# A four-layer graph network on one core: parametric activation for the attention's leaky rectifier, and all four heads' probabilities times values at once

## The chip, the cores and the metric

The kernel runs on one core of one Trainium2 chip. The metric is the device time of one execution in microseconds (us); lower is better. Engines are named as in the profile: PE (TensorE, matrix products), PEld (its weight loads), DVE (VectorE), ACT (ScalarE), POOL (GpSimd), SP (SyncE, which here only issues loads).

## What is computed

Eight graphs ("batches") of 1024 nodes with 128 features pass through four layers, each followed by a residual sum and a layer norm. The change is in the third layer, a graph attention with four heads of 32 features:

```
h = (x @ W_proj.T).reshape(B, N, 4, 32)
scores = s_left[:, :, None, :] + s_right[:, None, :, :] + adjacency[..., None] * we
scores = leaky_relu(scores, negative_slope=0.2)
scores = scores + (-9e15 * (adjacency <= 1e-5))[..., None]
attn = softmax(scores, axis=2)
agg = einsum('bijh,bjhd->bihd', attn, h).reshape(B, N, 128)
out = leaky_relu(x + agg + bias, negative_slope=0.5)
```

The other layers are an aggregation over the adjacency (layer 0), a convolution of 17 taps with a distance-weighted aggregation and gates (layer 1), and three hops over the adjacency (layer 3).

## The kernel before

The program is written for each engine by hand: every engine walks through the same list of steps (`in_order`) and takes those that it has a part in. Engines wait for each other by semaphores (`made`, `wait_full`, `may_fill`). An engine never goes past a step that waits.

The list is cut into cycles. `cycle(a, b, pa)` does the attention and the hops of batch b, and beside it, as filler, layers 0 and 1 of batch a = b + 1. So there are nine cycles: the first has no b, the last no a. Six of the nine (b = 0 to 5) are a hardware loop, `eng.Fori(0, B // 2 - 1)` with two cycles to a pass and three passes; in it the values that semaphores are waited for are computed in registers, outside it they are constants.

In a cycle, p runs from 1 to 17. Attention is cut into row tiles t of 128 rows (8 of them), and each tile into two pairs of heads g, so p = 2t + g. For one head (h) of one tile the steps are:

- `scores`: DVE makes z = adjacency term + right score and its row maximum in one instruction (L1314, 128x1024). ACT then makes relu(4(z + s_left)) into a buffer of its own (`relu`, L1004).
- `probs`: DVE makes the exponent's bias from the maximum in three small instructions (L1329, L1332, L1335, once a pair of heads), and adds z and the rectified part (L1344, 128x1024), since 5 lrelu(y) = y + relu(4y). ACT takes the exponential of 0.2 times that, with its row sum (L1011).
- `transpose`, at p + 1: PE transposes the 128x1024 probabilities in eight 128x128 blocks (L796); `to_sbuf`: ACT copies them from PSUM to the slot of that head in `pT`, four slots (L873).
- `attend`, at p + 2: PE multiplies probabilities by values for the two heads of the pair, 16 products of 32 output partitions each (L579, names R<-work,h). The trace has each as two MATMUL instructions, so 32 a pair.
- `to_turn`, `turn`, `turned`: ACT copies the tile's result, PE transposes it (L819), and DVE scales it and adds it to x (L1351 to L1367).

The last eight steps of a cycle (`start_attention`) run `scores` and `probs` of tile 0 of the next batch between the hops. `zbuf`, `relu` and `pT` are slices of one buffer, so the profile calls all of them "work". The order of the filler is given by a list of parts: adjacency transposes (p = 1, 2), the aggregate (p = 4, 5), the convolution (p = 8 to 11), and 16 units of the distance-weighted aggregation (p = 12 to 17).

Of the kernel before, what the change touches and what calls it, by code (L numbers as in the profile page):

```python
# [5 lines left out]
def gnn_stack_kernel(nc: bass.Bass, a, out: bass.AP):  # L6
# [16 lines left out]
    P = 128  # L23
# [69 lines left out]
    with ctx:  # L93
        def sb(name, shape, dt=f32):
            return ctx.enter_context(nc.sbuf_tensor(name, shape, dt))

        def sem(name):
# [57 lines left out]

        zbuf, relu, pT = work[:, 0:4, :], work[:, 4:6, :], work[:, 6:10, :]

# [22 lines left out]
        sl = sb("sl", [P, T, H])  # L180
        sl4 = sb("sl4", [P, T, H])
        zmax = sb("zmax", [P, T, H])
# [17 lines left out]
            "xn_made xn_hi_made xn_lo_made tanh_r tanh_z hid_made u_made v_made cand_made "  # L200
            "w_made w2_made o_made r1_made r1_nat h2_made sl_made sl4_made sr_made "
            "pad_made e_made z_made relu_made zr_made zsum leak eb p_made pT_made attT_made "
            "rs_inv att_scaled att_pre att_leak r2_made h3_made vk_made hop_read wh_made "
            "vk_hi_made vk_lo_made pT_used out_leak r3_made").split()
            + [f"ln{k}_{n}" for k in range(4) for n in ("stats", "mv", "eps", "pow", "neg", "rstd", "done")]}
# [9 lines left out]
               "g_lo_made": UNITS, "xn_made": 2, "xn_hi_made": 2, "xn_lo_made": 2,  # L215
               "sr_made": H, "pad_made": T, "e_made": T, "z_made": T * H, "relu_made": T * H,
               "zr_made": T * H, "zsum": 2 * T, "leak": 2 * T, "eb": 2 * T, "p_made": T * H,
               "pT_made": T * H, "attT_made": T, "att_scaled": T, "att_pre": T, "att_leak": T,
               "r2_made": T, "wh_made": 6, "vk_made": 2, "hop_read": 6, "vk_hi_made": 6,
               "vk_lo_made": 6, "rs_inv": T, "pT_used": T}  # L220

# [31 lines left out]
        ACT_START = ("t_hi_made", "h3_made", "pT_made", "sr_made", "x1T_hi")  # L253
        DVE_START = ("z_made", "zr_made", "hop_read", "g_lo_made", "r3_made")
        PE_START = ()
# [21 lines left out]
        def may_fill(eng, b, use):  # L277
            key, j = WHERE[use]
            for name, k in [READ_BY[USES[key][j - 1]]] if j else BEFORE[key]:
                value = count(name, b, k)  # L280
                if not isinstance(value, int) or value > 0:
                    eng.wait_ge(S[name], value)
            return slot[key[0]]
# [12 lines left out]
        def made(eng, name, b, k):  # L296

            eng.wait_ge(S[name], count(name, b, k))
# [8 lines left out]
        def in_order(eng, step, late):  # L307
# [122 lines left out]
            cycle(0, None, 0)  # L430
            with eng.Fori(0, B // 2 - 1) as i:
                cycle(i * 2 + 1, i * 2, 1)
                cycle(i * 2 + 2, i * 2 + 1, 0)
# [140 lines left out]
        def _(pe):  # L574
# [224 lines left out]
            def attend(b, pb, t, g):  # L799

                made(pe, "pT_made", b, H * t + 2 * g + 2)
                if t == 0 and g == 0:
                    both(b, "h2_made")
                if g == 0:
                    may_fill(pe, b, f"att{t}")
                q = slot["R0"]
                for j in range(T):
                    for h in (2 * g, 2 * g + 1):
                        last = mm(q[h * DH:(h + 1) * DH, 0:P], h2[:, j, h * DH:(h + 1) * DH],
                                  pT[:, h, col(j)], j == 0, j == T - 1)  # L810
                if g:
                    fill_done(last, f"att{t}")
                else:
                    last.then_inc(S["pT_used"], 1)

# [40 lines left out]
        def _(act):  # L856
# [117 lines left out]
            def project(a, pa):  # L974
                q = wait_full(act, a, "sl")
                copy(flat(sl[:, :, :]), q[:, 0:T * H], "sl_made")
                made(act, "sl_made", a, 1)
                copy(flat(sl4[:, :, :]), flat(sl[:, :, :]), "sl4_made", scale=4.0)

# [5 lines left out]
            def to_sbuf(b, pb, t, g, j):  # L985
                h = 2 * g + j
                i = t * H + h
                q = wait_full(act, b, f"pT{i}")
                if i == 0:
                    made(act, "r3_made", b, 0)  # L990
                if t and h < 2:
                    made(act, "pT_used", b, t)
                elif t:
                    wait_full(act, b, f"att{t - 1}")
                copy(pT[:, h, :], q[:, :], "pT_made")

            def scores(b, pb, t, g, j):
                h = 2 * g + j
                i = t * H + h
                if i == 0:  # L1000
                    made(act, "sl4_made", b, 1)
                made(act, "z_made", b, i + 1)
                made(act, "zr_made", b, max(i - 1, 0))
                act.activation(relu[:, h % 2, :], zbuf[:, h, :], ACT.Relu,  # L1004
                               bias=sl4[:, t, h:h + 1], scale=4.0).then_inc(S["relu_made"], 1)

            def probs(b, pb, t, g, j):
                h = 2 * g + j
                made(act, "eb", b, (t * H + h) // 2 + 1)
                made(act, "zr_made", b, t * H + h + 1)  # L1010
                act.activation(zbuf[:, h, :], zbuf[:, h, :], ACT.Exp, bias=ebias[:, t, h:h + 1],  # L1011
                               scale=SLOPE2, accum_out=rsum[:, t, h:h + 1])\
                    .then_inc(S["p_made"], 1)
# [33 lines left out]
        def _(dve):  # L1047
# [273 lines left out]
            def exp_bias(b, t, g):  # L1321


                if t == 0 and g == 0:
                    made(dve, "sl_made", b, 1)
                two = slice(2 * g, 2 * g + 2)
                done = 2 * t + g + 1
                made(dve, "z_made", b, 2 * done)
                dve.tensor_tensor(etmp[:, t, two], zmax[:, t, two], sl[:, t, two], add)\  # L1329
                    .then_inc(S["zsum"], 1)  # L1330
                made(dve, "zsum", b, done)
                dve.scalar_tensor_tensor(etmp[:, t, two], etmp[:, t, two], SLOPE2, etmp[:, t, two],  # L1332
                                         mul, mx).then_inc(S["leak"], 1)
                made(dve, "leak", b, done)
                dve.scalar_tensor_tensor(ebias[:, t, two], sl[:, t, two], SLOPE2, etmp[:, t, two],  # L1335
                                         mul, sub).then_inc(S["eb"], 1)

            def probs(b, pb, t, g, j):

                h = 2 * g + j  # L1340
                if h % 2 == 0:
                    exp_bias(b, t, h // 2)
                made(dve, "relu_made", b, t * H + h + 1)
                dve.tensor_tensor(zbuf[:, h, :], zbuf[:, h, :], relu[:, h % 2, :], add)\  # L1344
                    .then_inc(S["zr_made"], 1)

# [133 lines left out]
```

## Time and profile before

| | us |
|---|---|
| time, median of 3 runs (2256.33 to 2259.81) | 2257.39 |
| span of the profiled execution | 2266.9 |
| PE busy | 1739.3 |
| DVE busy | 1639.1 |
| ACT busy | 1287.8 |
| POOL busy | 151.9 |

The profiled execution has a span 9.5 us (0.4%) over the median; no time other than its span is given for it. Busy times are sums over the whole span; a matmul's end is modelled. One cycle with both a and b lasts about 263 us, so seven of them are most of the time.

### The profile page before, as it was taken

Reading aid. Unit: us, or ns where it says so; the run is one execution under the profiler, and the core shown is the slowest. Engines: PE = TensorE matmul, PEld = TensorE weight load, DVE = VectorE, ACT = ScalarE, POOL = GpSimd, SP = SyncE. Lnnn points to the kernel's source line nnn. Section 1 sums busy time; section 2 is a strip of 40 time slices with the busy share of each in tenths; the row PEclk is TensorE's granted clock in tenths of the full one; section 3 lists DMA queues with packets and bytes.
Section 4 is the critical chain, followed back from the end, with each engine's and each line's share of the span. In section 5 each row is a group of like instructions: output and inputs, shape, how many; then the busy total and the mean of one; then the engine's idle time right before and its main releaser. Section 6 shows DMA issues by size and latency. Waiting matters only on the chain. (4 is left out here: it accounts for less than half of the span.)

```text
span 2266.9 us, 43053 instructions
## 1 busy us (share of the span) xinstructions
PE 1739.3 (77%) x16627; PEld 1281.9 (57%) x16627; DVE 1639.1 (72%) x3279; ACT 1287.8 (57%) x1817; POOL 151.9 (7%) x168
## 2 busy tenths in 40 slices
PE   3585678887887778786888877877788867888755
PEld 2432565476555665466654765556654666547645
DVE  2254679777896678768797778967787687967962
ACT  2122667636683476726676366834767366744960
POOL 0000000001000100001000010001000010001201
PEclk8687799998899889998899989999899989999778
DMA  3100200102000110002001030002101020000100
GB/s 103 38 0 19 84 20 20 38 3 102 19 29 20 66 49 20 34 6 94 20 20 38 3 103 20 29 20 73 41 20 38 1 94 29 10 20 11 56 2 11
DMA packets 32441, 80.48 MB, mean 36 GB/s; under 512 B 4938, under 2 KB 14696, under 8 KB 32104
## 3 DMA queue, kind: packets, MB, share of 16 engines
q1 hardware_dynamic: 31080, 73.45, 9.7%
q0 software_dynamic: 1152, 4.19, 0.5%
q8 instruction: 137, 2.24, 0.4%
q14 instruction: 72, 0.59, 0.1%
HBM read 73.44 MB, written 4.19 MB: 34 GB/s over the span
## 5 line engine op out<-in xcount | busy, mean ns | idle before, releaser
L1011 ACT ACTIVATE work<-work,ebias 128x1024 f32<-128x1024 f32 x256 | 293.8, 1148 | 186.4 <-DVE work L1344 185.6
L796 PE MATMUL QB<-ident,work 128*128 128x128 f32 x2048 | 297.1, 298 | 30.1 <-ACT work L1011 25.2
L1344 DVE TENSOR_TENSOR work<-work 128x1024 f32<-128x1024 f32 x256 | 304.9, 1219 | 13.7 <-ACT work L1004 13.7
L1314 DVE CUSTOM_DVE_ANT_0 work<-escore,sr 128x1024 f32<-128x1024 f32 x256 | 306.4, 1221 | 7.6 <-ACT sr L873 4.0
L1004 ACT ACTIVATE work<-work,sl 128x1024 f32<-128x1024 f32 x256 | 286.8, 1145 | 39.9 <-DVE zmax L1314 39.9
L796 PEld LDWEIGHTS QB<-ident,work 128*128 128x128 f32 x2048 | 261.9, 155 | 65.5 <-issue 24.5
L579 PE MATMUL R<-work,h 128*32 128x128 f32 x4096 | 269.8, 289 | 31.1 <-DVE attn L1357 31.1
L579 PEld LDWEIGHTS R<-work,h 128*32 128x32 f32 x4096 | 231.0, 116 | 75.5 <-issue 66.7
L873 ACT ACTIVATE work<-QB 128x1024 f32<-128x1024 f32 x256 | 259.3, 1013 | 11.6 <-PE QB L796 9.3
L579 PE MATMUL R<-work,t_hi 128*128 128x128 f16 x2048 | 176.3, 221 | 5.1 <-DVE work L1100 5.1
L579 PE MATMUL R<-work,t_lo 128*128 128x128 f16 x1024 | 174.8, 221 | 0.0
L643 PE MATMUL QA<-ident,side 128*128 128x128 f32 x512 | 96.1, 349 | 97.5 <-DMA side<-in_adj 51.6
L579 PEld LDWEIGHTS R<-work,t_hi 128*128 128x128 f16 x2048 | 159.5, 98 | 8.9 <-issue 3.4
L1100 DVE TENSOR_TENSOR side<-side 128x512 f16<-128x512 f32 (+1 forms) x144 | 107.7, 748 | 62.9 <-ACT side L873 62.1
L539 POOL TENSOR_SCALAR rstd<-mv 128x8 f32<-128x8 f32 x32 | 8.5, 266 | 2079.4 <-DVE mv L1114 2079.4
L643 PEld LDWEIGHTS QA<-ident,side 128*128 128x128 f32 x512 | 76.9, 180 | 113.4 <-DVE t_lo L1097 70.1
L1097 DVE SCALAR_TENSOR_TENSOR t_lo<-QA,t_hi 128x512 f16<-128x512 f32 x128 | 85.2, 687 | 68.1 <-ACT t_hi L873 61.5
L873 ACT ACTIVATE t_hi<-QA 128x512 f16<-128x512 f32 x128 | 72.8, 600 | 93.9 <-PE QA L643 93.7
L579 PE MATMUL QA<-c_hi,w_hi 128*128 128x512 f16 x288 | 111.6, 387 | 13.8 <-DVE side L1205 13.8
L618 PE MATMUL QA<-ident,x 128*128 128x128 f32 x256 | 54.6, 384 | 82.6 <-DVE x L1125 38.3
L1408 DVE SCALAR_TENSOR_TENSOR work<-R,rinv,work 128x128 f32<-128x128 f32 x192 | 53.9, 343 | 80.6 <-PE R L579 80.6
L873 ACT ACTIVATE side<-side 128x512 f16<-128x512 f32 x128 | 80.4, 628 | 55.5 <-DVE side L1236 33.4
(209 smaller groups left out, 3732.7 us busy)
## 6 DMA issues: line engine op xcount, KB each, us to landing
side<-in_adj SPq DMA_DIRECT2D x64, 512.0 KB, 3.6
escore<-in_adj SPq DMA_DIRECT2D x64, 512.0 KB, 3.3
x<-in_x SPq DMA_DIRECT2D x8, 512.0 KB, 5.2
out<-x POOLq DMA_DIRECT2D x8, 512.0 KB, 5.2
work<-in_L_gnn_conv_w SPq DMA_DIRECT2D x1, 1088.0 KB
work<-in_L_gnn_w_ih SPq DMA_DIRECT2D x1, 384.0 KB
work<-in_L_gnn_w_hh SPq DMA_DIRECT2D x1, 192.0 KB
escore<-in_L_gnn_w_se SPq DMA_DIRECT2D x9, 1.5 KB
```

The lines of the kernel that those rows point to most:

```text
L579: return pe.matmul(o, lhsT, rhs, start=start, stop=stop)
L618: last = pe.transpose(q[:, col(t)], src[:, t, :], ident[:, :])
L643: last = pe.transpose(q[:, col(m)], adj_in[:, t % 2, col(4 * i + m)], ident[:, :])
L796: last = pe.transpose(q[:, col(j)], zbuf[:, h, col(j)], ident[:, :])
L873: act.activation(dst, src, ACT.Copy, scale=scale).then_inc(S[name], 1)
L1004: act.activation(relu[:, h % 2, :], zbuf[:, h, :], ACT.Relu, bias=sl4[:, t, h:h + 1], scale=4.0).then_inc(S["relu_made"], 1)
L1011: act.activation(zbuf[:, h, :], zbuf[:, h, :], ACT.Exp, bias=ebias[:, t, h:h + 1], scale=SLOPE2, accum_out=rsum[:, t, h:h + 1])\
L1097: dve.scalar_tensor_tensor(dst, src, scale, hi, mul, sub).then_inc(S[name], 1)
L1100: dve.tensor_tensor(dst, x, y, sub).then_inc(S[name], 1)
L1314: dve.tensor_tensor_reduce(out=zbuf[:, h, :], in0=e, in1=sr[:, h, :], scale=1.0, scalar=-3e38, op0=add, op1=mx, accum_out=zmax[:, t, h:h + ...
L1344: dve.tensor_tensor(zbuf[:, h, :], zbuf[:, h, :], relu[:, h % 2, :], add)\
L1408: ins = dve.scalar_tensor_tensor(vk[:, t, :], q[:, i * P:(i + 1) * P], rinv2[:, pb, t:t + 1], wh[:, t * P:(t + 1) * P], mul, add)
```

## The change

Four things differ.

1. ACT applies the leaky rectifier itself: `Prelu` with slope 0.2 and bias s_left, from `zbuf` into `zbuf`, in place of the rectifier into `relu`. DVE's sum of 128x1024 for each head is gone (256 in all), and the exponential waits for ACT's own result and the bias. Its scale is 1.
2. The bias is made in two small DVE instructions from the negated left score `nsl`, in place of three.
3. `attend` runs once a tile, at the p of the second pair, with 32 products whose heads go 0, 1, 2, 3 in turn. `pT` has six slots, taken in rotation; the two that are new are those that `relu` had.
4. The hardware loop is a Python loop: all nine cycles are written out, with constants for every wait.

```diff
-        zbuf, relu, pT = work[:, 0:4, :], work[:, 4:6, :], work[:, 6:10, :]
+        zbuf, pT = work[:, 0:4, :], work[:, 4:10, :]
+        TURNED = 6
...
-            with eng.Fori(0, B // 2 - 1) as i:
+            for i in range(B // 2 - 1):
...
             def attend(b, pb, t, g):
-                made(pe, "pT_made", b, H * t + 2 * g + 2)
-                if t == 0 and g == 0:
+                if g == 0:
+                    return
+                made(pe, "pT_made", b, H * t + H)
+                if t == 0:
                     both(b, "h2_made")
-                if g == 0:
-                    may_fill(pe, b, f"att{t}")
-                q = slot["R0"]
+                q = may_fill(pe, b, f"att{t}")
                 for j in range(T):
-                    for h in (2 * g, 2 * g + 1):
+                    for h in range(H):
                         last = mm(q[h * DH:(h + 1) * DH, 0:P], h2[:, j, h * DH:(h + 1) * DH],
-                                  pT[:, h, col(j)], j == 0, j == T - 1)
-                if g:
-                    fill_done(last, f"att{t}")
-                else:
-                    last.then_inc(S["pT_used"], 1)
+                                  pT[:, (t * H + h) % TURNED, col(j)], j == 0, j == T - 1)
+                fill_done(last, f"att{t}")
...
-                if t and h < 2:
-                    made(act, "pT_used", b, t)
-                elif t:
-                    wait_full(act, b, f"att{t - 1}")
-                copy(pT[:, h, :], q[:, :], "pT_made")
+                if i >= TURNED:
+                    wait_full(act, b, f"att{(i - TURNED) // H}")
+                copy(pT[:, i % TURNED, :], q[:, :], "pT_made")
...
-                act.activation(relu[:, h % 2, :], zbuf[:, h, :], ACT.Relu,
-                               bias=sl4[:, t, h:h + 1], scale=4.0).then_inc(S["relu_made"], 1)
+                act.activation(zbuf[:, h, :], zbuf[:, h, :], ACT.Prelu,
+                               bias=sl[:, t, h:h + 1], scale=1.0, alpha=SLOPE2)\
+                    .then_inc(S["leaky_made"], 1)
...
-                made(dve, "relu_made", b, t * H + h + 1)
-                dve.tensor_tensor(zbuf[:, h, :], zbuf[:, h, :], relu[:, h % 2, :], add)\
-                    .then_inc(S["zr_made"], 1)
```

The next rows are PE's in the last cycle, before: QB0 and QB1 are the two PSUM slots of the transposed probabilities, R0 that of the attention's result, h2 the values.

```order
L579 MATMUL R0<-work,h2 32x128 [waits att_scaled,pT_made]
L579 MATMUL R0<-work,h2 32x128 x15
L796 MATMUL QB0<-ident,work 128x128 [waits pT_made,p_made]
L796 MATMUL QB0<-ident,work 128x128 x7
L796 MATMUL QB1<-ident,work 128x128 [waits pT_made,p_made]
L796 MATMUL QB1<-ident,work 128x128 x7
L579 MATMUL R0<-work,h2 32x128 [waits pT_made]
L579 MATMUL R0<-work,h2 32x128 x15
L819 MATMUL R0<-ident,attT 128x128 [waits attT_made]
```

And the same place of the changed kernel:

```order
L797 MATMUL QB0<-ident,work 128x128 [waits pT_made,p_made]
L797 MATMUL QB0<-ident,work 128x128 x7
L797 MATMUL QB1<-ident,work 128x128 [waits pT_made,p_made]
L797 MATMUL QB1<-ident,work 128x128 x7
L580 MATMUL R0<-work,h2 32x128 [waits att_scaled,pT_made]
L580 MATMUL R0<-work,h2 32x128 x31
L817 MATMUL R0<-ident,attT 128x128 [waits attT_made]
```

The first pair's 16 products have moved behind the transposes of the next pair of heads, and with them the wait for DVE (att_scaled), which now stands one p later.

DVE in the last cycle, before, from the end of `turned` to the next tile's scores (ISA is the instruction of L1314):

```order
L1367 TENSOR_TENSOR x<-x,attn 128x128 [waits att_leak]
L1329 TENSOR_TENSOR etmp<-zmax,sl 128x2 [waits z_made]
L1332 SCALAR_TENSOR_TENSOR etmp<-etmp 128x2 [waits zsum]
L1335 SCALAR_TENSOR_TENSOR ebias<-sl,etmp 128x2 [waits leak]
L1344 TENSOR_TENSOR work<-work 128x1024 [waits relu_made] x2
```

And changed:

```order
L1357 TENSOR_TENSOR x<-x,attn 128x128 [waits att_leak]
L1325 TENSOR_TENSOR etmp<-nsl,zmax 128x2 [waits z_made]
L1328 SCALAR_TENSOR_TENSOR ebias<-etmp 128x2 [waits zsum]
L1310 ISA work,zmax<-escore,sr 128x1024 [waits e_made,filled_QB0_att]
```

Both sums and one small instruction are gone, and with them DVE's wait for ACT (relu_made). ACT has the same instructions in the same order as before, one table load at the start included; only what they wait for differs.

## Rows read from the trace of the kernel before

**Rows 1.** The page's head: span, and each engine's busy time.

```profile
span 2266.9 us, 43053 instructions
PE 1739.3 (77%) x16627; PEld 1281.9 (57%) x16627; DVE 1639.1 (72%) x3279; ACT 1287.8 (57%) x1817; POOL 151.9 (7%) x168
```

**Rows 2.** Groups by line: count, busy us, mean ns, idle before, its releaser.

```profile
L1344 DVE TENSOR_TENSOR work<-work 128x1024 f32<-128x1024 f32 x256 | 304.9, 1219 | 13.7 <-ACT work L1004 13.7
L1011 ACT ACTIVATE work<-work,ebias 128x1024 f32<-128x1024 f32 x256 | 293.8, 1148 | 186.4 <-DVE work L1344 185.6 <-issue 0.5
L1004 ACT ACTIVATE work<-work,sl 128x1024 f32<-128x1024 f32 x256 | 286.8, 1145 | 39.9 <-DVE zmax L1314 39.9
L1332 DVE SCALAR_TENSOR_TENSOR etmp<-etmp 128x2 f32<-128x2 f32 x128 | 20.7, 162 | 4.7
```

**Rows 3.** Who waited for whom: us in total, times, longest us.

```profile
ACT work L1011 <- DVE work L1344: 185.6, 86, 5.0
PE R L579 <- DVE attn L1357: 31.1, 20, 2.8
```

**Rows 4.** Busy us by stage, of the cycle with b = 3 and the last.

```profile
core 0: us, PE busy (x) PEld busy (x) DVE busy (x) ACT busy (x) POOL busy (x), PEclk, DMA share, GB/s
1041.00:1102.00 61.00, 45.08 (x514) 41.87 (x514) 45.95 (x96) 40.20 (x55) 9.94 (x12) 0.85 0.27 87
1102.00:1131.00 29.00, 20.66 (x148) 13.98 (x150) 21.10 (x39) 20.85 (x30) 3.48 (x4) 0.82 0.06 19
1131.00:1166.00 35.00, 33.69 (x261) 20.75 (x257) 32.75 (x52) 23.09 (x32) 0.00 (x0) 1.00 0.09 31
1166.00:1211.00 45.00, 35.73 (x281) 21.13 (x279) 40.71 (x72) 39.69 (x60) 0.00 (x0) 0.92 0.07 24
1211.00:1305.00 94.00, 76.52 (x878) 59.31 (x877) 63.26 (x157) 36.29 (x51) 4.09 (x6) 0.96 0.05 18
2114.00:2188.00 74.00, 55.29 (x560) 46.54 (x562) 66.39 (x131) 68.75 (x93) 0.00 (x0) 0.84 0.09 29
```

**Rows 5.** ACT in order of time: start us, us, what, idle before and releaser.

```profile
1.20 1.28 ACT L863 ACT_TABLE_LOAD   x1 [1.20 <-PEq L1468]
...
1069.73 1.15 ACT L1011 ACTIVATE work<-work,ebias 128x1024 f32<-128x1024 f32 x1 [1.52 <-DVE work L1344]
...
2128.93 0.26 ACT L873 ACTIVATE attT<-R 128x128 f32<-128x128 f32 x1
...
2142.36 0.26 ACT L873 ACTIVATE attT<-R 128x128 f32<-128x128 f32 x1
```

**Rows 6.** DVE in order of time, around a hop's end and the loop's jump.

```profile
1298.21 1.12 DVE L1408 SCALAR_TENSOR_TENSOR work<-R,rinv,work 128x128 f32<-128x128 f32 x4
...
1303.80 0.64 DVE L1114 BATCH_NORM_AGGREGATE mv<-stats 128x2 f32<-128x6 f32 x8 [0.15 <-DVE stats L1110]
1307.41 1.29 DVE L1097 SCALAR_TENSOR_TENSOR t_lo<-QA,t_hi 128x512 f16<-128x512 f32 x2 [2.97 <-issue]
```

**Rows 7.** PE in order of time: a transpose, one pair's products, a hop's end, two pairs.

```profile
1148.20 1.04 PE L796 MATMUL QB<-ident,work 128*128 128x128 f32 x8
...
1151.34 1.94 PE L579 MATMUL R<-work,h 128*32 128x128 f32 x32 [0.81 <-DVE attn L1357]
...
1296.33 0.22 PE L579 MATMUL R<-work,t_lo 128*128 128x128 f16 x1
...
2185.22 3.29 PE L579 MATMUL R<-work,h 128*32 128x128 f32 x64
```

**Rows 8.** Tile R in two stretches of 0.2 us of those 64: records in flight.

```profile
2185.80:2186.00 0.20, 0.20 (x8) 0.20 (x4) 0.00 (x0) 0.00 (x0) 1.00 0.00 0
2186.60:2186.80 0.20, 0.20 (x14) 0.20 (x12) 0.00 (x0) 0.00 (x0) 1.00 0.00 0
```

**Rows 9.** POOL in order of time: the last norm of the cycles b = 0, 5 and 6.

```profile
512.62 0.24 POOL L539 TENSOR_SCALAR rstd<-mv 128x8 f32<-128x8 f32 x1 [43.06 <-DVE mv L1114]
...
1829.41 0.24 POOL L539 TENSOR_SCALAR rstd<-mv 128x8 f32<-128x8 f32 x1 [43.17 <-DVE mv L1114]
...
2089.58 1.01 POOL L539 TENSOR_SCALAR rstd<-mv 128x8 f32<-128x8 f32 x1 [43.05 <-DVE mv L1114]
```

**Rows 10.** Line 431 on PE's sequencer: the loop's branch, ns min/median/max.

```profile
L431 PEldq COMPARE_BRANCH  x3: 82/3392/3557, 766.4 to 1820.3; - x3
```

More of the change, by code:

```diff
@@ L180, in gnn_stack_kernel @@
         sl = sb("sl", [P, T, H])
-        sl4 = sb("sl4", [P, T, H])
+        nsl = sb("nsl", [P, T, H])
         zmax = sb("zmax", [P, T, H])
@@ L200, in gnn_stack_kernel @@
             "xn_made xn_hi_made xn_lo_made tanh_r tanh_z hid_made u_made v_made cand_made "
-            "w_made w2_made o_made r1_made r1_nat h2_made sl_made sl4_made sr_made "
-            "pad_made e_made z_made relu_made zr_made zsum leak eb p_made pT_made attT_made "
+            "w_made w2_made o_made r1_made r1_nat h2_made sl_made nsl_made sr_made "
+            "pad_made e_made z_made leaky_made zsum eb p_made pT_made attT_made "
             "rs_inv att_scaled att_pre att_leak r2_made h3_made vk_made hop_read wh_made "
-            "vk_hi_made vk_lo_made pT_used out_leak r3_made").split()
+            "vk_hi_made vk_lo_made out_leak r3_made").split()
             + [f"ln{k}_{n}" for k in range(4) for n in ("stats", "mv", "eps", "pow", "neg", "rstd", "done")]}
@@ L215, in gnn_stack_kernel @@
                "g_lo_made": UNITS, "xn_made": 2, "xn_hi_made": 2, "xn_lo_made": 2,
-               "sr_made": H, "pad_made": T, "e_made": T, "z_made": T * H, "relu_made": T * H,
-               "zr_made": T * H, "zsum": 2 * T, "leak": 2 * T, "eb": 2 * T, "p_made": T * H,
+               "sr_made": H, "pad_made": T, "e_made": T, "z_made": T * H, "leaky_made": T * H,
+               "zsum": 2 * T, "eb": 2 * T, "p_made": T * H,
                "pT_made": T * H, "attT_made": T, "att_scaled": T, "att_pre": T, "att_leak": T,
                "r2_made": T, "wh_made": 6, "vk_made": 2, "hop_read": 6, "vk_hi_made": 6,
-               "vk_lo_made": 6, "rs_inv": T, "pT_used": T}
+               "vk_lo_made": 6, "rs_inv": T}
         READ_BY = {"x0T": ("x0T_lo", 1), "y": ("y_lo_made", 1), "l0_0": ("rs_made", 1),
@@ L253, in gnn_stack_kernel @@
         ACT_START = ("t_hi_made", "h3_made", "pT_made", "sr_made", "x1T_hi")
-        DVE_START = ("z_made", "zr_made", "hop_read", "g_lo_made", "r3_made")
+        DVE_START = ("z_made", "hop_read", "g_lo_made", "r3_made")
         PE_START = ()
@@ L977, in project @@
                 made(act, "sl_made", a, 1)
-                copy(flat(sl4[:, :, :]), flat(sl[:, :, :]), "sl4_made", scale=4.0)
+                copy(flat(nsl[:, :, :]), flat(sl[:, :, :]), "nsl_made", scale=-1.0)
             def s_right(a, pa):
@@ L1000, in scores @@
                 if i == 0:
-                    made(act, "sl4_made", b, 1)
+                    made(act, "nsl_made", b, 1)
                 made(act, "z_made", b, i + 1)
-                made(act, "zr_made", b, max(i - 1, 0))
-                act.activation(relu[:, h % 2, :], zbuf[:, h, :], ACT.Relu,
-                               bias=sl4[:, t, h:h + 1], scale=4.0).then_inc(S["relu_made"], 1)
+                act.activation(zbuf[:, h, :], zbuf[:, h, :], ACT.Prelu,
+                               bias=sl[:, t, h:h + 1], scale=1.0, alpha=SLOPE2)\
+                    .then_inc(S["leaky_made"], 1)
             def probs(b, pb, t, g, j):
@@ L1009, in probs @@
                 made(act, "eb", b, (t * H + h) // 2 + 1)
-                made(act, "zr_made", b, t * H + h + 1)
+                made(act, "leaky_made", b, t * H + h + 1)
                 act.activation(zbuf[:, h, :], zbuf[:, h, :], ACT.Exp, bias=ebias[:, t, h:h + 1],
-                               scale=SLOPE2, accum_out=rsum[:, t, h:h + 1])\
+                               scale=1.0, accum_out=rsum[:, t, h:h + 1])\
                     .then_inc(S["p_made"], 1)
@@ L1324, in exp_bias @@
                 if t == 0 and g == 0:
-                    made(dve, "sl_made", b, 1)
+                    made(dve, "nsl_made", b, 1)
                 two = slice(2 * g, 2 * g + 2)
@@ L1328, in exp_bias @@
                 made(dve, "z_made", b, 2 * done)
-                dve.tensor_tensor(etmp[:, t, two], zmax[:, t, two], sl[:, t, two], add)\
+                dve.tensor_tensor(etmp[:, t, two], nsl[:, t, two], zmax[:, t, two], sub)\
                     .then_inc(S["zsum"], 1)
                 made(dve, "zsum", b, done)
[L1332 to L1336, printed above, removed]
+                dve.scalar_tensor_tensor(ebias[:, t, two], etmp[:, t, two], SLOPE2, etmp[:, t, two],
+                                         mul, ALU.min).then_inc(S["eb"], 1)
             def probs(b, pb, t, g, j):
```

## The prediction

> **What bounds the kernel now.** I read the page's head first [rows 1]: PE is busy 77% of the span, DVE 72%, ACT 57%, so no engine is full, and what a removed instruction is worth depends on the stage it stands in. The groups by line [rows 2] then show what the change takes: 256 sums on DVE of 1219 ns, and on ACT an exponential that sat idle 185.6 us behind them. The table of waits [rows 3] says the same, and adds 31.1 us in which PE, at a pair's products, waited for DVE to have read the previous tile's result. Last come the busy times by stage of one steady cycle, 1041 to 1305 us [rows 4]. The reader should see five different limits in them:
>
> - A, 1041 to 1102 (adjacency, aggregate): 61 us, no engine over 46. Chains of waits.
> - B, 1102 to 1131 (norm, start of layer 1): 29 us, each engine about 21. Chains again.
> - C, 1131 to 1166 (convolution): PE 33.7 of 35. PE sets the pace.
> - D, 1166 to 1211 (the units): DVE 40.7 and ACT 39.7 of 45. These two, in turns.
> - E, 1211 to 1305 (last units, gates, hops): 94 us, PE 76.5; attention is only at its ends.
>
> In the last cycle there is no filler. From one tile to the next it takes 2142.36 - 2128.93 = 13.43 us [rows 5], and in 74 us DVE is busy 66.4, ACT 68.8 [rows 4].
>
> **The work that goes.** Sums: 32 a batch at 1219 ns, 39 us of DVE, a little less where two follow each other. One small instruction of 162 ns [rows 2] a pair of heads: 16 x 0.16 = 2.6 us. Together about 40 us of DVE in the 264 of a cycle, where it is busy 203.8 [rows 4]. On ACT one 128x1024 instruction replaces another of the same shape. No row shows Prelu. Its nearest rows are the rectifier, 1145 ns, and the exponential, 1148 ns, two functions with the same shape and the same time [rows 2]; I take 1145 and keep, for the range, the upper bound of two passes (2290).
>
> **Products of four heads.** One pair's 32 matmuls take 1.94 us [rows 7]. A transpose of eight blocks takes 1.04, less a tail of about 0.2 that is about 107 ns for 128 columns of f32; 32 of these one after another would be 3.4 us, so a pair already runs two streams side by side. Would four heads in turn run four? The trace has a place where they do: at the very end two pairs stand back to back, and their 64 take 3.29 us, not 2 x 1.94 = 3.88 [rows 7]. Within them a stretch with one pair has 8 matmuls and 4 weight loads in flight in 0.2 us, the stretch where the second pair joins has 14 and 12 [rows 8]. So I take four streams: 64 x 107 / 4 = 1.7 us and a tail of 0.3, 2.0 a tile in place of 3.88. That is 1.9 x 8 = 15 us of PE a batch. The other bound is no gain but the second start and end, about 0.2 a tile. The Trainium skill ("TensorE: Matmul & The Clock Gate", "Measured speedup vs the span model") has three column tiles at 2.38 times one, not three times. By that rate four streams would take about 0.4 us a tile longer than I take, and the total would be some 10 us later, since only stages C and A turn PE's time into time. The row of 14 in flight covers only the overlap of two pairs and cannot refute it.
>
> The wait of PE for att_scaled moves one p later, where DVE's `turned` is long done, so I count the 31.1 us [rows 3] as gone where PE sets the pace. Behind it stand filler matmuls. A new wait could be ACT's copy into a rotating slot, which needs `attend` of tile (i - 6) // 4. PE issues that `attend` one p before the transposes which the same copy waits for anyway, so it adds nothing.
>
> **What each stage gives back, a batch.**
>
> - A, 4 us. At 1069.73 the exponential starts 1.52 us late behind a sum, and the copy and product of the next aggregate stand behind it [rows 5]: about 1.3. Two to three pairs' products lie in the aggregate, which PE sets: 2. The adjacency's loads give 0 to 1.
> - B, 2 us. The chain norm, ACT, transposes, ACT, DVE has no sum in it, only ACT's order. Bounds 0 and 4 (four sums).
> - C, 5 us. PE loses three pairs (the row at 1151.34 is one of them, 5.8 in all) and gets half as many tiles of 2.0, so 2.9; the wait before a pair (0.81 in [rows 7]) 0.8; and most of 1.3 idle [rows 4].
> - D, 4.5 us. DVE falls by the sums of about three tiles, 12 of them, 14 us, and ACT is next with its unchanged 39.7 of 45. That is the floor; I take 40.5.
> - E, 2.5 us. The last hop ends on PE at 1296.55 [rows 7], DVE reads it at 1298.21 [rows 6], right behind a pair of sums: 1.6. The rest is the pair of products in the last units.
>
> Together 18 us, over seven batches 126.
>
> **The last cycle.** DVE loses four sums and two small instructions a tile, 5 us, and ACT is left to set the pace. Its own work is 68.75 / 74 of 13.43, 12.5 us; with a few short starts I take 12.7. So 0.7 a tile, 5 us for seven and a half tiles; the 64 products at the end go from 3.29 to 2.0 [rows 7], 1.3; the first cycle's four sums give about 2. Together 8.
>
> **The loop.** After a jump back, DVE's first instruction came 2.97 us late with nothing to wait for [rows 6], and PE's branch took 3.4 and 3.56 us where it jumped, 0.08 where it fell through [rows 10]. Two jumps, 6 us. Beside that, the cycle outside the loop lasts 2089.58 - 1829.41 = 260.2 us, the five before it (1829.41 - 512.62) / 5 = 263.4 [rows 9]; six such cycles are 19 us, the jumps included. The cycle outside may owe some of it to something else, so the bounds are 6 and 19; I take 18, since its steps are the same.
>
> **The sum.** 126 + 8 + 18 = 152 us from the profiled span of 2266.9 is 2115; that span is 0.4% over the median of the runs shown. In the same ratio the median of 2257.4 becomes 2105. A change under 0.2% (4.5 us) could not be told from none here.
>
> **Rivals.**
>
> 1. *The coupling was worth more than its stages show: 2045.* Each engine runs in order, so a wait that I count as part of a chain may be an echo of the 185.6 us. For it: the 40 us that DVE loses are far more than my 18, and PE's work in a cycle is 211.7 us [rows 4], 197 after the change. At 86% busy, where it is at 80% now, a cycle would last 229, 35 less, and the whole 7 x 35 + 26 = 271 less. Half way between my 18 and that is 26.5 a batch: 186 + 26 = 212, or 2055 of span, 2046 of time. Against: PE's idle time in A, B and E hangs on norms, gates and loads that have no attention in them. Chance 0.20.
> 2. *PE's streams or ACT give less: 2175.* If four heads run no faster than two and two, C loses 3 and A 2; if ACT, once the next bound in D, stays at its 88%, D gives 1. Then about 8 a batch, 56 + 6 + 18 = 80, so 2177. For it: D has two engines near 90%. Against: rows 8. Chance 0.20.
> 3. *Slower, by Prelu on ACT: 2295.* If it takes x us more than the rectifier, D pays 12x and A to C about 8x in each batch, 20x against the 18 won; from x = 0.9 the batches lose. At two passes, x = 1.145: 5 a batch, 35, the last cycle 30 heads x 1.145 less 5, 29, the loop -18: about +46, and with the rest 2295. Against: two functions with one time. Another way to the same side are table loads. The one in the trace takes 1.28 us [rows 5]; if Prelu shared no table with the exponential, 32 more a batch would be 41 us on ACT. The Trainium skill ("ScalarE activation tables: per-element evaluation and per-set limits", "What a function is on this engine") has two functions of different sets one load apart. The changed program has one load in all. Chance of both 0.05.
> 4. *No change:* everything hidden behind chains, and the unrolled code pays for fetching what the loop saved. The cycles outside the loop already run so, and faster. Chance 0.02.
>
> **How the numbers follow.** The forecast, 2105 with 2070 to 2145 as its own range, has 0.53. Range for all: 2040 to 2172, which takes in most of rivals 1 and 2 and leaves out rival 3, the far part of 1 and the end of 2. Faster 0.93, within 0.2% 0.02, slower 0.05.
>
> **What would show it.** Right: Prelu at 1145 ns, the exponential's idle time under 40 us; 64 products at 2.0 us with 16 or more in flight; the steady cycle at 242 to 247 us; C near 30; D near 40.5 with ACT over 95% busy; no idle "issue" of 3 us near the former jumps. Wrong: an exponential that now waits for its bias because DVE's order puts `probs` behind a filler that waits; ACT's copies waiting for `attend`; products of four heads still at 3.3 us or more; the clock of PE lower in C than the 1.00 that it has now, because of new gaps.

## The result and the profile after

The changed kernel takes 2152.24 us (median of 4 runs, 2151.36 to 2157.27), the kernel before beside it 2258.6 (4 runs). The ratio is 0.9542, 95% interval 0.9523 to 0.956: 106 us less, where 152 were forecast. In a later series the same two kernels gave 0.9494 (0.9477 to 0.951), since before took 2266.2 there and the changed kernel 2152.24 again. So the ratio of this pair moves by half a per cent between series (the three later ones ran on three chips), and kernels are compared below with those run beside them wherever the difference is small.

The page's head answers [rows 1]:

```profile
span 2150.4 us, 40616 instructions
PE 1627.0 (76%) x16627; PEld 1188.3 (55%) x16627; DVE 1335.9 (62%) x2895; ACT 1282.1 (60%) x1817; POOL 144.3 (7%) x168
```

The groups by line answer [rows 2]. The sum and one small instruction are gone, Prelu takes the rectifier's time to the nanosecond or so, the products of the four heads take about half of what the pairs took, and the exponential is still idle for 76 us, behind its bias now. The last row is the products' group of the kernel before:

```profile
L797 PE MATMUL QB<-ident,work 128*128 128x128 f32 x2048 | 312.7, 307 | 72.9 <-ACT work L1007 68.8 <-ACT work L871 3.2
L1007 ACT ACTIVATE work<-work,ebias 128x1024 f32<-128x1024 f32 x256 | 293.6, 1147 | 76.4 <-DVE ebias L1328 75.5
L999 ACT ACTIVATE work<-work,sl 128x1024 f32<-128x1024 f32 x256 | 285.7, 1144 | 26.6 <-DVE zmax L1310 26.6
L580 PE MATMUL R<-work,h 128*32 128x128 f32 x4096 | 140.1, 295 | 1.1 <-ACT work L871 1.1
...
L579 PE MATMUL R<-work,h 128*32 128x128 f32 x4096 | 269.8, 289 | 31.1 <-DVE attn L1357 31.1
```

For the busy times by stage the bounds are the same instructions in both traces: the norm that ends a cycle, the norm behind the aggregate, DVE's sum for the distances (`s_sum`), its first instruction on the finished convolution (`conv2`), its product in the twelfth of the 16 units, and the next cycle's norm. So B and C are 24 and 40 us here, not the 29 and 35 of [rows 4]. First the kernel before, the cycle b = 3, stages A to E; then the changed kernel, and as its last row 74 us of the last cycle.

```profile
1041.41:1101.83 60.42, 45.08 (x514) 41.87 (x514) 45.37 (x92) 40.20 (x55) 9.76 (x12) 0.86 0.27 88
1101.83:1125.98 24.15, 17.98 (x119) 12.21 (x119) 16.58 (x26) 18.79 (x28) 3.65 (x4) 0.79 0.07 23
1125.98:1165.59 39.61, 35.96 (x281) 22.11 (x282) 37.02 (x64) 24.74 (x32) 0.00 (x0) 1.00 0.08 27
1165.59:1210.91 45.32, 36.05 (x285) 21.54 (x283) 41.03 (x71) 40.01 (x62) 0.00 (x0) 0.92 0.07 24
1210.91:1304.64 93.73, 76.61 (x878) 59.31 (x877) 63.35 (x158) 36.38 (x51) 3.81 (x5) 0.96 0.05 17
```

```profile
991.28:1047.29 56.01, 42.13 (x514) 39.35 (x514) 35.77 (x80) 40.21 (x55) 9.77 (x12) 0.83 0.28 95
1047.29:1071.37 24.08, 14.95 (x119) 9.73 (x119) 11.72 (x22) 18.89 (x28) 3.58 (x4) 0.79 0.07 22
1071.37:1104.70 33.33, 31.80 (x281) 18.86 (x282) 27.58 (x51) 24.28 (x32) 0.00 (x0) 1.00 0.09 33
1104.70:1147.12 42.42, 32.22 (x285) 18.36 (x283) 31.59 (x59) 39.71 (x62) 0.00 (x0) 0.92 0.07 26
1147.12:1237.18 90.06, 73.40 (x878) 56.90 (x877) 58.95 (x153) 36.17 (x51) 3.81 (x4) 0.97 0.05 19
1999.00:2073.00 74.00, 50.04 (x567) 41.15 (x565) 39.82 (x94) 66.81 (x91) 0.00 (x0) 0.77 0.07 23
```

In this cycle A gives back 4.4 us, B 0.1, C 6.3, D 2.9, E 3.7, together 17.3. It is one of the better cycles. POOL's last norm, at 491.28 and 1974.10 after and at 512.62 and 2089.58 before [rows 9], gives the mean of six: (2089.58 - 512.62 - 1974.10 + 491.28) / 6 = 15.7 us a cycle. The first part, up to that norm, is 21.3 us shorter. The last cycle, from one such norm to the last one, hardly changes, 162.57 us after 163.62:

```profile
491.28 0.24 POOL L540 TENSOR_SCALAR rstd<-mv 128x8 f32<-128x8 f32 x1 [40.79 <-DVE mv L1110]
...
1974.10 1.01 POOL L540 TENSOR_SCALAR rstd<-mv 128x8 f32<-128x8 f32 x1 [41.50 <-DVE mv L1110]
...
2136.67 0.25 POOL L540 TENSOR_SCALAR rstd<-mv 128x8 f32<-128x8 f32 x1 [57.42 <-DVE mv L1110]
```

PE in order of time in the last cycle shows why. One tile in the middle of it, and then the products of the last tile:

```profile
2025.62 1.05 PE L797 MATMUL QB<-ident,work 128*128 128x128 f32 x8
2027.43 1.09 PE L797 MATMUL QB<-ident,work 128*128 128x128 f32 x8 [0.76 <-ACT work L1007]
2031.55 4.01 PE L797 MATMUL QB<-ident,work 128*128 128x128 f32 x16 [3.03 <-ACT work L1007]
2035.49 3.05 PE L580 MATMUL R<-work,h 128*32 128x128 f32 x64
...
2070.42 1.95 PE L580 MATMUL R<-work,h 128*32 128x128 f32 x64 [1.11 <-ACT work L871]
```

The 64 products take 1.95 us where PE is at its full level, as forecast (2.0). In the middle of the cycle they take 3.05: PE stands still for 3.03 us in each tile, and the 16 transposes behind that gap take 4.01 us, where the two groups of 8 ahead of it take 1.05 and 1.09. From one attT row to the next it is still 13.46 us (13.43 in [rows 5]), though DVE has fallen from 66.4 busy of 74 to 39.8. In those 74 us ACT waited for PE's products:

```profile
ACT attT L871 <- PE R L580: 6.6, 6, 2.1
```

In the 74 us of before it waited for DVE's sums instead, 3.5 us, and not for these products.

### The profile page after: what moved, and what is told of

It reads as the page before. It is cut to its first block and busy times, and to the rows that moved or that the text cites. A ratio compares the mean times of both kernels' runs of the same rounds, so it can differ in the third digit from the quotient of the medians.

```text
span 2150.4 us, 40616 instructions
## 1 busy us (share of the span) xinstructions
PE 1627.0 (76%) x16627; PEld 1188.3 (55%) x16627; DVE 1335.9 (62%) x2895; ACT 1282.1 (60%) x1817; POOL 144.3 (7%) x168
## 5 line engine op out<-in xcount | busy, mean ns | idle before, releaser
L797 PE MATMUL QB<-ident,work 128*128 128x128 f32 x2048 | 312.7, 307 | 72.9 <-ACT work L1007 68.8
L1007 ACT ACTIVATE work<-work,ebias 128x1024 f32<-128x1024 f32 x256 | 293.6, 1147 | 76.4 <-DVE ebias L1328 75.5
L797 PEld LDWEIGHTS QB<-ident,work 128*128 128x128 f32 x2048 | 274.9, 161 | 111.4 <-ACT work L1007 83.9
L999 ACT ACTIVATE work<-work,sl 128x1024 f32<-128x1024 f32 x256 | 285.7, 1144 | 26.6 <-DVE zmax L1310 26.6
L644 PE MATMUL QA<-ident,side 128*128 128x128 f32 x512 | 101.9, 364 | 85.3 <-DMA side<-in_adj 47.7
L580 PE MATMUL R<-work,h 128*32 128x128 f32 x4096 | 140.1, 295 | 1.1 <-ACT work L871 1.1
L644 PEld LDWEIGHTS QA<-ident,side 128*128 128x128 f32 x512 | 82.9, 190 | 100.4 <-DMA side<-in_adj 55.3
L580 PEld LDWEIGHTS R<-work,h 128*32 128x32 f32 x4096 | 120.6, 119 | 24.6 <-issue 18.3
L580 PE MATMUL QA<-t_hi,ident 128*128 128x512 f16 x128 | 52.3, 408 | 81.4 <-DVE side L1232 52.8
L619 PE MATMUL QA<-ident,x 128*128 128x128 f32 x256 | 49.2, 355 | 83.9 <-DVE x L1121 33.5
L580 PE MATMUL QA<-c_lo,w_hi 128*128 128x512 f16 x288 | 111.2, 386 | 0.0
```

The source lines that it names most:

```text
L580: return pe.matmul(o, lhsT, rhs, start=start, stop=stop)
L619: last = pe.transpose(q[:, col(t)], src[:, t, :], ident[:, :])
L644: last = pe.transpose(q[:, col(m)], adj_in[:, t % 2, col(4 * i + m)], ident[:, :])
L797: last = pe.transpose(q[:, col(j)], zbuf[:, h, col(j)], ident[:, :])
L999: act.activation(zbuf[:, h, :], zbuf[:, h, :], ACT.Prelu, bias=sl[:, t, h:h + 1], scale=1.0, alpha=SLOPE2)\
```

## The experiments

Ratios are to the kernel before, run beside each; "less than before" is worked out from the ratio, and the medians give 0 to 3 us more; "cycle" is the mean of the six from the norm that ends b = 0 to that of b = 6 and "last cycle" the stretch behind it, both from the one trace of each kernel.

**Which part gives what.** Three kernels, each with the loop written out.

```diff
-            with eng.Fori(0, B // 2 - 1) as i:
+            for i in range(B // 2 - 1):
```

> The kernel before with only its loop over pairs of batches written out seven cycles long. Theory (the forecast's term): the two jumps a pair cost some 3 us each and the cycles inside a loop lose a little more to waits whose target is worked out in a register, so 18 us go (6 to 19 by the two bounds): 2240, and the 3-us gaps before the first operation of each pair are gone. Rival: engines other than the one that ends last stood at the jump, and the path hardly did: 2250 or more (under 8 us).

```diff
 # written out, and the Prelu, nsl and bias lines of the change; attend, pT and pT_used as before
+                act.activation(zbuf[:, h, :], zbuf[:, h, :], ACT.Prelu, ...
-        zbuf, relu, pT = work[:, 0:4, :], work[:, 4:6, :], work[:, 6:10, :]
+        zbuf, pT = work[:, 0:4, :], work[:, 6:10, :]
```

> Written out, with the parametric activation and the bias in two operations, but the probabilities times values still in pairs of heads and from four slots. Theory: VectorE loses one addition of 1.2 us a head, but what bounds the shared stretches is TensorE, so this is the smaller half: 15 to 35 us under the kernel that is only written out, 2205 to 2225. Rival: the wait of the exponential for VectorE (185.6 us of idle before) was the path, and this edit alone takes it away: 50 us or more under the written-out kernel, 2190 or less.

```diff
 # written out, and attend and to_sbuf of the change; rectifier, sum and bias as before
+        zbuf, pT = work[:, 0:4, :], work[:, 5:10, :]
+        relu = work[:, 4, :].bitcast(f16).rearrange("p (k n) -> p k n", k=2)
+        TURNED = 5
```

> Written out, with the products of all four heads in turn once a row tile, but the rectifier as before: ScalarE's fourfold Relu and VectorE's addition. The Relu's result is kept in 16 bits, so that both of its buffers fit in one slot, and the turned probabilities have five slots. Theory: TensorE's 270 us of these products halve, and this is the larger half of the gain, 40 to 65 us under the written-out kernel: 2175 to 2200. Rival: the time that TensorE gains is lost in waiting for VectorE, which still has the additions: under 25 us, 2215 or more; and if the last cycle pays for the later products, it becomes longer than the 163.6 us of before.

| kernel | ratio (95%) | less than before, us | cycle, us | last cycle, us |
|---|---|---|---|---|
| before | 1 | | 262.8 | 163.6 |
| written out | 0.9977 (0.9964 to 0.999) | 5 | 260.4 | 162.7 |
| and Prelu | 0.9773 (0.9757 to 0.979) | 51 | 255.4 | 156.6 |
| and four heads | 0.9936 (0.9917 to 0.9955) | 14 | 259.5 | 166.7 |
| the whole change | 0.9542 (0.9523 to 0.956) | 103 | 247.1 | 162.6 |

The loop gave 5 us (2 to 8 by the interval), not 18: the rival was right. With the loop in the program DVE has two gaps of some 3 us with nothing to wait for, the one in [rows 6] and this one, 6.2 us together; written out it has none over 1.7. This row is in order of time on DVE of the kernel before:

```profile
778.57 1.29 DVE L1097 SCALAR_TENSOR_TENSOR t_lo<-QA,t_hi 128x512 f16<-128x512 f32 x2 [3.20 <-issue]
```

Prelu alone gave 46, more than expected and less than its rival said. Four heads alone gave 9, its rival's side. But on top of Prelu the four heads gave 52, and on top of the four heads Prelu gave 89. The two don't add: 46 + 9 is 55, and together they give 98. The whole change was run in another series than the other three, which can make some 11 us of difference and not 43; the cycles say the same, 5.0 and 0.9 less alone and 13.3 together. The groups of the kernel with four heads alone show why. (The rectifier's result is 16 bits wide in it, to leave room for a fifth slot; it takes 1143 ns and the sum 1219, as before.) Its products take 143 us where two pairs took 261 to 271, and PE spends most of the time won waiting for the exponential, 100 us (25 in the kernel before), which itself waits 191 us for DVE's sum. The transposes also take longer, 319 us and not 297, at a granted clock of 0.87 over the run (0.90 in the kernel written out):

```profile
L1008 ACT ACTIVATE work<-work,ebias 128x1024 f32<-128x1024 f32 x256 | 293.6, 1147 | 191.4 <-DVE work L1341 191.3
L798 PE MATMUL QB<-ident,work 128*128 128x128 f32 x2048 | 318.8, 311 | 105.7 <-ACT work L1008 100.2
L581 PE MATMUL R<-work,h 128*32 128x128 f32 x4096 | 142.9, 299 | 1.1 <-ACT work L872 1.1
```

**DVE's time or the chain.** First five slots for six, as the control, then the same with an idle sum on DVE.

```diff
+        zbuf, pT = work[:, 0:4, :], work[:, 5:10, :]
+        TURNED = 5
```

> The changed kernel with five slots for the turned probabilities instead of six. Theory: the copy that a sixth slot would free stands on ScalarE behind the copy of the attended tile, which waits for the same products anyway, so the sixth slot is worth nothing: within 4 us of 2152. Rival: the slots set how far the copies run ahead of the products: 5 to 25 us slower, 2157 to 2177.

```diff
                 if h % 2 == 0:
                     exp_bias(b, t, h // 2)
+                made(dve, "spare", b, max(t * H + h - 1, 0))
+                dve.tensor_tensor(by_tile(spare[:, h % 2, :]), id8, id8, add)\
+                    .then_inc(S["spare"], 1)
```

> The same with five slots, and on VectorE one idle addition of 1024 columns a head where the rectifier's addition stood (the identity plus itself into an unused half slot), which no other engine waits for. It puts back VectorE's busy time and leaves out the step between the activation and the exponential. Theory: what the parametric activation gave beside the products of all four heads is VectorE's time, so it is lost again: 2215 to 2245, and the exponential waits more than 150 us for its bias. Rival: it was the chain from engine to engine that cost, and VectorE has room: 2175 or less.

Five slots: 0.9525 (0.9504 to 0.9546), cycle 246.3: the sixth slot is worth nothing that can be measured. With the idle sum: 0.9754 (0.9735 to 0.9774), cycle 254.3, last cycle 164.1, and the exponential waits 98 us, between what theory and rival said. The idle sum costs 52 us, against 89 between the kernel with four heads alone and the whole change. So some six tenths of what Prelu gives beside the four heads is VectorE's time (8.0 of 12.4 us by the cycles). The rest, by subtraction, goes with the step from engine to engine; this difference also holds the third small instruction. The idle sums, by their group, cost what the real ones did:

```profile
L1340 DVE TENSOR_TENSOR work<-ident 128x1024 f16<-128x1024 f32 x256 | 304.7, 1218 | 0.0
L1008 ACT ACTIVATE work<-work,ebias 128x1024 f32<-128x1024 f32 x256 | 293.7, 1148 | 100.3 <-DVE ebias L1329 98.4
```

**The order of the 64 products.**

```diff
-                for j in range(T):
-                    for h in range(H):
+                for j, h in [(j, 2 * k + i) for k in range(2) for j in range(T) for i in range(2)]:
```

> The changed kernel with one thing moved: within the one step a row tile, the 64 products are issued as 8 row tiles of heads 0 and 1 in turn and then 8 of heads 2 and 3. Theory: how many column groups work beside each other is set by the order in which TensorE gets the products, so two at a time run again, these products take some 270 us instead of 140, and about half of the 8 us a cycle that they gave beside the parametric activation is lost or more: 2180 to 2215. Rival: with all 64 issued in one piece the weight loads run far enough ahead for the groups to overlap in any order: within 5 us of 2152.

0.9788 (0.9761 to 0.9814), with medians of 2221 against 2265 us: the theory was right, the order decides. The group is at 228.3 us and not the 270 of the theory, between the 140 of four in turn and the 271 of separate pairs; that some overlap remains where the two pairs meet, as in [rows 8], would explain it. The cycle is 255.5, the same as with Prelu and separate pairs (255.4): there the one step a tile gives nothing, the four streams give all. The last cycle is 175.4 us long. A gap in it, the transposes and the products behind it, and then the products of its last tile, 3.29 us where four in turn took 1.95 in the same place:

```profile
2085.37 4.01 PE L797 MATMUL QB<-ident,work 128*128 128x128 f32 x16 [3.02 <-ACT work L1006]
2089.31 4.22 PE L580 MATMUL R<-work,h 128*32 128x128 f32 x64
...
2142.56 3.29 PE L580 MATMUL R<-work,h 128*32 128x128 f32 x64 [1.11 <-ACT work L870]
```

Four in turn are, by tile R in the changed kernel's last tile, 16 matmuls in flight in 0.2 us (8 and 14 in [rows 8]):

```profile
2070.60:2070.80 0.20, 0.20 (x16) 0.20 (x12) 0.00 (x0) 0.00 (x0) 1.00 0.00 0
2071.00:2071.20 0.20, 0.20 (x16) 0.20 (x10) 0.00 (x0) 0.00 (x0) 1.00 0.00 0
```

**The exponential's wait.**

```diff
 # DVE, in scores, behind the second score of a pair, and no longer in probs
+                if h % 2:
+                    exp_bias(b, t, h // 2)
```

> The changed kernel, with the bias of the exponential worked out on VectorE right behind the second score of its pair, ahead of the work that waits for TensorE. Theory: the 76 us for which the exponential waits for its bias are partly on the path (the transposes wait 69 us for the exponential), so 8 to 25 us go: 2127 to 2144, and the wait on the bias falls under 20 us. Rival: the exponential is early enough wherever the cycle is bound by something else; the wait shrinks, and the time stays within 4 us of the changed kernel's 2152.

Both were wrong: 0.9599 (0.9583 to 0.9614), 13 us slower than the changed kernel by the ratios. That is hardly more than what differs between series, but its cycle is 249.1, where six traces with the changed kernel's cycles, one of them with five slots, have 246.3 to 247.5. The wait did go, all of it, and nothing was gained. So either the 76 us were no part of the path, or the same bias made earlier costs as much elsewhere. Where the cost lies stays open: in one cycle, between its first two norms, ACT's copy of the attended tile waited 7.7 us for PE (3.4 in the changed kernel) and a norm's transposes 6.9 us for ACT (2.4), in the waits of that stretch:

```profile
ACT attT L871 <- PE R L580: 7.7, 4, 3.5
...
PE QA L619 <- ACT x L888: 6.9, 1, 6.9
```

**The last cycle.** Three kernels change it alone.

```diff
+                    if a is None:
+                        at("attend", p - 2)
                     at("transpose", p - 1, 0)
```

> The changed kernel, but in the last cycle, where no other batch runs beside the attention, TensorE gets a tile's 64 products ahead of the next tile's first 16 transposes instead of behind them. Theory: ScalarE's copy of the attended tile waits there for products that stand behind the transposes, 0.7 to 1 us a tile; with the products first the last cycle shortens from 162.6 us to 156 to 159, and the time to 2146 to 2149. Rival: the transposes then come late by as much, the tile period of 13.46 us stays, and the time is within 1.5 us of 2152.

```diff
 # PE's attend; a pair for g = 0 and for g = 1 in the last cycle, fill_done behind the second
+                paired = b == B - 1
+                    for h in (2 * g, 2 * g + 1) if paired else range(H):
```

> The changed kernel, but in the last cycle the products are issued in pairs of heads as before, each pair one step earlier. Theory: the last cycle lost its gain because TensorE stands still for 3 us in each tile and then works at its lower level; in pairs no gap is over 1.5 us, so the granted clock of the attention there is 0.95 and not 0.76, the last cycle takes 156 to 158 us and not 162.6, and the time is 0.2 to 0.35% under the changed kernel run beside it. Rival: the six slots or the later order hold it at 162, and nothing changes.

```diff
                     at("turn", turning)
+                    if a is None and p % 2 == 0:
+                        step("spare", b, pb)
 # on PE: 8 x mm(q[:, half(0)], w_hi[:, 2, :], four tiles of w_hi, True, True)
```

> The changed kernel, and in the last cycle alone TensorE gets 8 idle products of 512 columns once a tile, in the gap of 3.02 us in which it waits for the exponential. Nobody reads them. Theory: the lower level of the clock, not the place of the products, costs the last cycle its gain. With the gap filled the 16 transposes behind it take about 2.1 us and not 4.01, the 64 products about 2.0, and the last cycle falls to 156 to 158.5 us: 0.2 to 0.3% less time. Rival: the products stand behind 16 transposes whatever the clock, and the copy waits for them: 161 us or more, or longer by the added work.

> The changed kernel, unchanged, as the measure for the two kernels that alter its last cycle: 0.954 of the time of before, and again 162 to 163 us in the last cycle at a granted clock below 0.8 in its attention.

The windows of each kernel over the last cycle's attention, up to its first norm, in this order: the changed kernel again, products first, in pairs, kept busy; then the kernel before, the one only written out, and the one with Prelu and separate pairs. The column behind POOL is PE's clock.

```profile
1975.49:2079.32 103.83, 66.71 (x750) 54.67 (x749) 61.44 (x152) 90.55 (x122) 14.59 (x11) 0.75 0.10 31
```

```profile
1977.29:2086.45 109.16, 59.40 (x754) 50.52 (x752) 60.86 (x152) 90.53 (x122) 14.50 (x12) 0.84 0.09 30
```

```profile
1976.34:2075.95 99.61, 67.64 (x755) 56.66 (x753) 61.35 (x152) 90.12 (x122) 14.40 (x11) 0.93 0.11 33
```

```profile
1975.68:2075.04 99.36, 66.98 (x817) 49.63 (x815) 61.36 (x152) 90.01 (x122) 14.41 (x11) 0.93 0.10 33
```

```profile
2089.58:2193.38 103.80, 75.53 (x754) 63.06 (x753) 93.67 (x194) 91.09 (x122) 23.05 (x11) 0.83 0.10 31
2072.28:2176.07 103.79, 64.22 (x753) 54.33 (x751) 93.68 (x194) 91.12 (x122) 23.05 (x11) 0.98 0.09 31
2033.82:2131.54 97.72, 66.09 (x753) 55.55 (x751) 61.37 (x152) 89.75 (x122) 14.41 (x11) 0.95 0.10 33
```

With the sums still on DVE the clock cost nothing here: 0.83 or 0.98, the stretch lasts 103.8 us. Without them, and with the products in pairs at 0.95, it lasts 97.7. With the products in one step the clock is 0.75 and the 6.1 us are lost again.

Products first fell through: the last cycle grew from 162.6 to 169.0 us (ratio 0.9547, 0.9522 to 0.9572). PE now waited 3.93 us for ACT's copy ahead of the products, and they took 3.64. The clock was higher than the changed kernel's here, 0.84 against 0.75, and the stretch 5.3 us longer, so the mean clock alone does not explain this kernel:

```profile
2012.22 3.64 PE L583 MATMUL R<-work,h 128*32 128x128 f32 x64 [3.93 <-ACT work L874]
2015.79 2.42 PE L800 MATMUL QB<-ident,work 128*128 128x128 f32 x16
```

In pairs the last cycle is 158.9 us against 163.3, a little above what was expected, and the time 2146.63 (2145.72 to 2150.89), 5.6 less than the changed kernel beside it (2147.11 to 2156.7), or 0.26%; 0.9473 (0.9461 to 0.9485) of before. It has the lowest median of all, by little: the two ranges overlap. Kept busy, the products stay where they are, PE has more to do, and the last cycle is 159.1 all the same, above the 156 to 158.5 expected and under the rival's 161. In a tile's rows of that kernel the gap is 1.30, the 64 products take 1.95, and the idle products of the next tile start 12.48 us after these:

```profile
2015.27 1.89 PE L582 MATMUL QA<-w_hi 128*128 128x512 f16 x8
2018.46 1.09 PE L799 MATMUL QB<-ident,work 128*128 128x128 f32 x8 [1.30 <-ACT work L1015]
2020.50 1.10 PE L799 MATMUL QB<-ident,work 128*128 128x128 f32 x8 [0.95 <-ACT work L1015]
2021.52 1.95 PE L582 MATMUL R<-work,h 128*32 128x128 f32 x64
...
2027.75 1.89 PE L582 MATMUL QA<-w_hi 128*128 128x512 f16 x8
```

So with the order of the real products as it was and only the gap filled, the last cycle falls from 163.3 to 159.1 us, by 4.2: the clock took most of its gain. Against the kernel with Prelu and separate pairs (156.6) some 2 us are still missing, both in pairs and kept busy, and stay open; some tiles of both still have rows at the lower level (a granted clock of 0.93). (Its whole time, 2153.79 with runs from 2142.32 to 2159.86, is too scattered to tell 4 us.)

**Before, once more.**

> The kernel before, unchanged, for a second trace of it. Theory: the first trace caught an execution some 9 us longer than the median, so part of the 2.4 us a cycle by which the written-out kernel is shorter is scatter: cycles inside the loop average 261.5 to 262.3 here and the writing out gave 1 to 2 us a cycle. Rival: the jump costs 3 us a pair and the register waits more, and the cycles average 262.8 again.

The cycles average 262.3 us and DVE's two gaps are there again (2.74 and 3.13 us), 5.9 us together. This trace is from the series in which before took 2266.2, so it says little on scatter; that a jump leaves DVE one such gap, it confirms.

## Why the prediction was right, and what of it was not

The time lies in the range for all rivals (2040 to 2172) and in the forecast's direction, but above the forecast's own range, 2070 to 2145, and 47 us above the forecast. By the number it is nearer to rival 2 (2175), whose conditions did not come true: four heads ran twice as fast as two and two, and ACT in D rose from 88% to 94%. Two sums of the prediction are slightly off: 2115 in the ratio of the runs is 2106, and 46 us more than 2257 is 2303, where rival 3 has 2295 with a rest that is not given. By steps:

- **Prelu's price: right.** 1144 ns against 1145 [rows 2]; rival 3 is gone. The Trainium skill ("ScalarE activation tables: per-element evaluation and per-set limits", "What a function is on this engine") states that with the same operands the instruction costs the same, and that two functions in one set need no switch. The trace agrees: 1144 ns beside the exponential's 1147, and one table load, of 1.28 us, as in [rows 5].
- **Products of four heads: right.** 1.95 us where 2.0 was forecast and 3.88 stood before; 140 us in all against 270. The Trainium skill ("TensorE: Matmul & The Clock Gate", "Measured speedup vs the span model") has three column tiles at 2.38 times one; 2.4 us was the estimate from that rate, and the trace at full clock does not show it. That the wait for DVE's `attn` [rows 3] goes was right too.
- **The loop: wrong.** 18 taken, 5 measured (2 to 8). The lower bound, two jumps of 3 us [rows 6, 10], was the answer. The upper one read the shorter cycle outside the loop as a gain from leaving it, and the forecast chose near the wrong end.
- **The stages: mis-sized.** 18 us a batch were forecast, and a cycle of 242 to 247; 247.1 came. The traces give 15.7 a cycle, of which a sixth of the jumps' 6.2, 1.0, belongs to the loop, and 1.0 to the fact that the profiled execution of before lay 8.3 us over its median: some 13.7, so 96 over seven batches and not 126. A (4.4 against 4), C (6.3 against 5) and E (3.7 against 2.5) were not overrated in the cycle shown, B (0.1 against 2) and D (2.9 against 4.5) were. ACT is the busiest engine in D, 39.71 of 42.42 us, 94% and not the 98% that 40.5 took.
- **The working added what does not add.** Sums were costed where DVE sets the pace, products where PE does, and the two were added. The three written-out kernels show that in the same stretch each waits for the other: alone 46 and 9, together 98. The total was less wrong than the way to it. Rival 1's mechanism, coupling, was real; its size was not.
- **The exponential's idle time: wrong.** Under 40 us was forecast, 76 came, by the very wait that was named as the sign of failure. Taking it away made the kernel no faster, so it looks like an echo, a wait that only repeats a delay from elsewhere; that is argued and not shown, since the same edit may have cost something else.
- **The last cycle: wrong.** 6.3 forecast (5 and 1.3), 1.05 measured. ACT was to set the pace alone, 12.7 us a tile, and it does where PE is at its full level: 12.48 with the gap filled, and with Prelu and separate pairs the last cycle came down by 7.0 us. With whole-tile products PE stood still for 3 us in each tile, the granted clock of the attention was 0.76 and not the 0.83 of before, and ACT's copy of the attended tile waited for PE's work at the lower level, 6.6 us in 74. That wait is the term the sum left out. The clock was watched for stage C, where it stayed at 1.00, and not here.

Of the 47 us, the loop is some 13, the last cycle 5, the stages 30. That the total still came within the range is in part luck: the gains of the two engines were added up, which the runs refute.

## What to carry to other kernels

Before adding the gains of two edits on different engines, ask what each is worth without the other: where engines wait for each other in turn, the first may give little and the second most, and only runs of each alone tell. Do not count a long wait in the table as time to be won before a run without it is faster. After a change that gathers an engine's work into larger pieces, look at the gaps between the pieces: where nothing else filled it, a gap of 3 us on TensorE cost more than the larger pieces saved there, and idle work in it won back 4.2 of some 6 us.

## What the runs showed of the hardware

- Products into four groups of 32 columns all ran beside each other when issued in turn: 64 took 1.95 us in turn, and 3.29 as two pairs back to back, both in the kernel before [rows 7] and with the pairs in one step.
- In the last cycle TensorE's transposes took mostly 1.09 us for 8 in the kernel kept busy, with gaps of up to 1.30 us, and 4.01 for 16 behind a gap of 3.02 in the changed kernel, with a granted clock of 0.93 against 0.75 over the attention. The levels are 2.4 and 1.2 GHz. With the sums still on DVE the lower clock cost nothing: the attention took 103.8 us at 0.83 and at 0.98.
- A jump back of the program left DVE idle for 2.7 to 3.2 us with nothing to wait for. Two of them were 6.2 us and writing the loop out gave 5 (2 to 8), so the waits whose targets come from a register cost nothing that could be found beside them.
- The kernel before took 2257.5, 2258.6, 2265.3 and 2266.2 us (medians) in four series, the changed one 2152.24 in both of its own.
